# A vision tower in one kernel: bias products of the last expert layer placed first, and its end worked by token halves

### What does this kernel compute?

```python
up = jnp.einsum('td,edh->teh', xt, Wup) + bup
gate = jnp.einsum('td,edh->teh', xt, Wgate) + bgate
h = jax.nn.silu(up) * gate * fs[:, :, None]
out = jnp.einsum('teh,ehd->td', h, Wdown) + fs @ bdown
...
h = _layernorm(h + _L1_ffn_ref(h, ...), axis=-1)
```

### What does the change do?

The four bias matmuls come ahead of all pairs and open the accumulators. They go by chunk with the two halves next to each other; the first half's uses rows 0 to 63 of the array, the second's rows 64 to 127. Pairs 0 to 27 go as before. Of pairs 28 to 31 first the first half's 24 matmuls come, then the second half's 24, with the turning of the first half's three tiles between pairs 29 and 30. The end (residual, turning, statistics, scale) follows by half; each turned tile has a bank of its own. ScalarE scales tiles 0, 1, 2 and 5, VectorE tiles 3 and 4, and the stores go in the order 0, 1, 2, 3, 5, 4.

```diff
@@ -42,8 +42,9 @@
 EPS = 1e-5
 NEG = -1e30
 CYCLES = 3
-DVE_TILES, ACT_TILES = (0, 1, 2, 3), (4, 5)
-STORES = (0, 4, 1, 5, 2, 3)
+DVE_TILES, ACT_TILES = (3, 4), (0, 1, 2, 5)
+STORES = (0, 1, 2, 3, 5, 4)
+LAST = 4
 WU = 2 * XP
 WS = 4
 HS = 4
@@ -326,6 +327,7 @@
         s_o_psum = sem("s_o_psum")
         s_o_ready = sem("s_o_ready")
         s_ones_ready = sem("s_ones_ready")
+        s_nmr_ready = sem("s_nmr_ready")
         s_u_psum = sem("s_u_psum")
         s_r_ready = sem("s_r_ready")
         s_mean_psum = sem("s_mean_psum")
@@ -475,6 +477,10 @@
         def values_of(layer):
             return hb if layer == 0 else ha
 
+        def result(i):
+
+            return ps[0:TT, (4 + i) % 8, 0:E]
+
         def pass_io(cy):
 
             return [(hb, res), (res, xc), (xc, res)][cy]
@@ -865,35 +871,43 @@
 
             pe.wait_ge(s_fs_ready, 1)
             pe.wait_ge(s_ld_misc, 48)
+            def down(p, half):
+
+                for c in range(EC):
+                    for w_part, h_part in ((0, 0), (0, 1), (1, 0)):
+                        ins = pe.matmul(ps[:, 2 * half + c, 0:HALF],
+                                        w_parts[:, (WU + p) % WS, w_part, c * P:(c + 1) * P],
+                                        h_parts[:, p % HS, h_part, hs_(half)],
+                                        start=False, stop=(p == XP - 1 and w_part == 1))
+                return ins
+
+            def turn_result(half):
+
+                pe.wait_ge(s_y_ready, half + 1)
+                for i in range(half * TTN // 2, (half + 1) * TTN // 2):
+                    for c in range(EC):
+                        ins = pe.transpose(result(i)[:, c * P:(c + 1) * P], res[:, c, i * TT:(i + 1) * TT], ident)
+                    ins.then_inc(s_yt_psum, 1)
+
+            for c in range(EC):
+                for half in range(2):
+                    pe.matmul(ps[:, 2 * half + c, 0:HALF], bdown[NX * half:NX * half + NX, c * P:(c + 1) * P],
+                              fst[NX * half:NX * half + NX, :], start=True, stop=False)
             for p in range(XP):
                 pe.wait_ge(s_whi_ready, WU + p + 1)
                 pe.wait_ge(s_wlo_ready, WU + p + 1)
                 pe.wait_ge(s_hhi_ready, p + 1)
                 pe.wait_ge(s_hlo_ready, p + 1)
-                for half in range(2):
-                    for c in range(EC):
-                        for w_part, h_part in ((0, 0), (0, 1), (1, 0)):
-                            ins = pe.matmul(ps[:, 2 * half + c, 0:HALF],
-                                            w_parts[:, (WU + p) % WS, w_part, c * P:(c + 1) * P],
-                                            h_parts[:, p % HS, h_part, hs_(half)],
-                                            start=(p == 0 and w_part == 0 and h_part == 0), stop=False)
-                        if p == XP - 1:
-                            ins = pe.matmul(ps[:, 2 * half + c, 0:HALF],
-                                            bdown[NX * half:NX * half + NX, c * P:(c + 1) * P],
-                                            fst[NX * half:NX * half + NX, :], start=False, stop=True)
-                    if p == XP - 1:
-                        ins.then_inc(s_y_done, 1)
-                if p < XP - 1:
-                    ins.then_inc(s_y_psum, 1)
-
-            for i in range(TTN):
-                if i % (TTN // 2) == 0:
-                    pe.wait_ge(s_y_ready, 2 * i // TTN + 1)
-                for c in range(EC):
-                    ins = pe.transpose(ps[0:TT, 4 + i // 2, (i % 2) * E + c * P:(i % 2) * E + (c + 1) * P],
-                                       res[:, c, i * TT:(i + 1) * TT], ident)
-                if i % 2:
-                    ins.then_inc(s_yt_psum, 1)
+                ins = down(p, 0)
+                if p < XP - LAST:
+                    down(p, 1).then_inc(s_y_psum, 1)
+            ins.then_inc(s_y_done, 1)
+            for p in range(XP - LAST, XP):
+                if p == XP - LAST // 2:
+                    turn_result(0)
+                ins = down(p, 1)
+            ins.then_inc(s_y_done, 1)
+            turn_result(1)
 
 
         @block.scalar
@@ -1176,14 +1190,17 @@
                 if AHEAD <= p + 1 < XP:
                     split_weights(WU + p + 1)
             act.preload_act_table_set(LOG_EXP)
-            act.wait_ge(s_ag_ready, TTN)
-            act.activation(sdf[:], ag[:, :, 1], ACT.Ln, bias=C("eps", TT)).then_inc(s_ln_ready, 1)
-            act.wait_ge(s_ln_ready, 7)
-            act.activation(rsf[:], sdf[:], ACT.Exp, scale=-0.5).then_inc(s_rsf_ready, 1)
-            act.wait_ge(s_rsf_ready, 2)
-            for i in ACT_TILES:
-                act.activation(ofin[:, i], ps[0:TT, 4 + i // 2, (i % 2) * E:(i % 2 + 1) * E], ACT.Identity,
-                               bias=nmr[:, i:i + 1], scale=rsf[:, i:i + 1]).then_inc(s_out_act_ready, 1)
+            for half in range(2):
+                mine = slice(half * TTN // 2, (half + 1) * TTN // 2)
+                act.wait_ge(s_ag_ready, (half + 1) * TTN // 2)
+                act.activation(sdf[:, mine], ag[:, mine, 1], ACT.Ln, bias=C("eps", TT)).then_inc(s_ln_ready, 1)
+                act.wait_ge(s_ln_ready, 7 + half)
+                act.activation(rsf[:, mine], sdf[:, mine], ACT.Exp, scale=-0.5).then_inc(s_rsf_ready, 1)
+                act.wait_ge(s_nmr_ready, half + 1)
+                for i in ACT_TILES:
+                    if i // (TTN // 2) == half:
+                        act.activation(ofin[:, i], result(i), ACT.Identity, bias=nmr[:, i:i + 1], scale=rsf[:, i:i + 1])\
+                           .then_inc(s_out_act_ready, 1)
 
 
         @block.gpsimd
@@ -1651,23 +1668,25 @@
                     weigh_hidden(q + LEAD - HEAD)
                 split_hidden(q)
             for half in range(2):
+                first = half * TTN // 2
+                mine = slice(first, first + TTN // 2)
                 v.wait_ge(s_y_done, half + 1)
                 v.tensor_tensor(res[:, :, hs_(half)], ps[:, 2 * half:2 * half + 2, 0:HALF], ha[:, :, hs_(half)], ALU.add)\
                  .then_inc(s_y_ready, 1)
-            for i in range(TTN + 1):
-                if i < TTN:
-                    v.wait_ge(s_yt_psum, i // 2 + 1)
-                    v.bn_stats(bn[:, i], ps[0:TT, 4 + i // 2, (i % 2) * E:(i % 2 + 1) * E]).then_inc(s_bn_ready, 1)
-                if i >= 1:
-                    v.wait_ge(s_bn_ready, i)
-                    v.bn_aggr(ag[:, i - 1], bn[:, i - 1]).then_inc(s_ag_ready, 1)
-            v.wait_ge(s_rsf_ready, 1)
-            v.wait_ge(s_ag_ready, TTN)
-
-            v.scalar_tensor_tensor(nmr[:], ag[:, :, 0], -1.0, rsf[:], ALU.mult, ALU.mult).then_inc(s_rsf_ready, 1)
+                for i in range(first, first + TTN // 2 + 1):
+                    if i < first + TTN // 2:
+                        v.wait_ge(s_yt_psum, i + 1)
+                        v.bn_stats(bn[:, i], result(i)).then_inc(s_bn_ready, 1)
+                    if i > first:
+                        v.wait_ge(s_bn_ready, i)
+                        v.bn_aggr(ag[:, i - 1], bn[:, i - 1]).then_inc(s_ag_ready, 1)
+                v.wait_ge(s_rsf_ready, half + 1)
+                v.wait_ge(s_ag_ready, first + TTN // 2)
+                v.scalar_tensor_tensor(nmr[:, mine], ag[:, mine, 0], -1.0, rsf[:, mine], ALU.mult, ALU.mult)\
+                 .then_inc(s_nmr_ready, 1)
             for i in DVE_TILES:
-                v.tensor_scalar(ofin[:, i], ps[0:TT, 4 + i // 2, (i % 2) * E:(i % 2 + 1) * E], ag[:, i, 0:1],
-                                rsf[:, i:i + 1], ALU.subtract, ALU.mult).then_inc(s_out_ready, 1)
+                v.tensor_scalar(ofin[:, i], result(i), ag[:, i, 0:1], rsf[:, i:i + 1], ALU.subtract, ALU.mult)\
+                 .then_inc(s_out_ready, 1)
 
 
 # ---- launch: one core; kernel() only lays the inputs out ----
```

### What does the profiler show before the change?

One profiled execution on the slowest core, in us unless ns is written; L12 is line 12 of the kernel. 1 busy time (PEld: TensorE's weight loads), 2 busy tenths in 40 slices (PEclk: granted clock), 3 DMA queues, 4 the chain that ended last, 5 costly groups with the idle time before them and its releaser, 6 DMA issues.

```text
span 361.2 us, 6631 instructions
## 1 busy us (share of the span) xinstructions
PE 321.5 (89%) x2561; PEld 270.1 (75%) x2561; DVE 218.1 (60%) x441; ACT 181.6 (50%) x359; POOL 140.1 (39%) x170
## 2 busy tenths in 40 slices
PE   4989979878988797898779999999999899999991
PEld 3866657655554475676479999989999799899971
DVE  0024489641345578654347997866268889974515
ACT  1114566535444485554446666555554556556611
POOL 0000124100000017621257899878866456554400
PEclk9999989999899999579989999999999999999997
DMA  7999900030000000000000000000399993000002
GB/s 250 437 458 405 412 24 3 3 116 2 0 0 0 2 0 2 1 2 3 3 0 0 3 0 2 0 3 2 83 230 225 228 230 72 0 2 3 0 2 65
DMA packets 8606, 29.52 MB, mean 82 GB/s; under 512 B 1600, under 2 KB 2816, under 8 KB 8192
## 3 DMA queue, kind: packets, MB, share of 16 engines
q1 hardware_dynamic: 8576, 29.10, 25.7%
HBM read 28.36 MB, written 0.74 MB: 81 GB/s over the span
## 4 chain that ended last, share of the span: by engine, by line
PE 61%; DVE 18%; DMA 7%; issue 5%; ACT 5%; SPq 1%; POOL 0%; DVEq 0%; ACTq 0%
PE ps L856 19%; PE ps L876 9%; DMA tmp<-fs_dram 5%; PE ps L501 4%; PE ps L489 4%; PE ps L734 3%; DVE into L1638 2%; PE ps L667 2%; PE ps L638 2%; PE ps L519 2%; PE ps L609 2%; DVE h_parts L1622 2%; PE ps L659 2%; PE ps L742 2%; PE ps L556 2%
## 5 line engine op out<-in xcount | busy, mean ns | idle before, releaser
L856 PE MATMUL ps<-parts 128*128 128x288 f32 x768 | 106.4, 299 | 4.6 <-POOL parts L1239 2.2
L856 PEld LDWEIGHTS ps<-parts 128*128 128x128 f32 x768 | 103.9, 190 | 6.2 <-ACT parts L933 4.2
L1233 POOL TENSOR_TENSOR parts<-into,parts 128x256 fp32r<-128x256 f32 x64 | 50.7, 809 | 27.7 <-ACT parts L933 27.4
L876 PE MATMUL ps<-h_parts,parts 128*128 128x288 f32 x384 | 52.9, 297 | 1.2 <-DVE h_parts L1622 0.6
L876 PEld LDWEIGHTS ps<-h_parts,parts 128*128 128x128 f32 x384 | 51.3, 188 | 3.2 <-issue 2.4
L1207 POOL TENSOR_TENSOR xr<-ha,cst 128x216 f32<-128x216 f32 x16 | 9.5, 613 | 81.0 <-ACT ha L949 65.4
L1233 POOL TENSOR_TENSOR parts<-wdown,parts 128x256 fp32r<-128x256 f32 x32 | 28.3, 885 | 24.8 <-ACT parts L933 24.8
L1168 ACT ACTIVATE qt<-ps,bup 128x576 f32<-128x576 f32 x32 | 23.8, 742 | 23.5 <-PE ps L856 23.4
L1622 DVE TENSOR_TENSOR h_parts<-into,h_parts 128x576 fp32r<-128x576 f32 x32 | 28.6, 900 | 11.3 <-ACT h_parts L1153 11.3
L1256 POOL TENSOR_TENSOR into<-qt,hb 128x576 f32<-128x576 f32 x22 | 31.8, 1446 | 7.2 <-ACT hb L1171 7.2
L933 ACT ACTIVATE parts<-into 128x256 fp32r<-128x256 f32 x64 | 26.0, 410 | 6.4 <-PE ps L856 6.4
(11 more groups left out here) (222 smaller groups left out, 517.3 us busy)
## 6 DMA issues: line engine op xcount, KB each, us to landing
tmp<-fs_dram SPq DMA_DIRECT2D x18, 288.0 KB, 11.5
wdown<-wdown_in SPq DMA_DIRECT2D x1, 4096.0 KB, 36.4
big<-patches_in SPq DMA_DIRECT2D x3, 576.0 KB, 8.0
cx<-fs_dram SPq DMA_DIRECT2D x6, 288.0 KB, 10.2
xc<-fs_dram SPq DMA_DIRECT2D x4, 288.0 KB, 11.0
psb<-fs_dram SPq DMA_DIRECT2D x4, 288.0 KB, 12.3
into<-wa_in SPq DMA_DIRECT2D x2, 512.0 KB, 7.8
into<-wa_in SPq DMA_DIRECT2D x1, 1024.0 KB, 4.8
```

The costliest lines, as they stand in the source:

```text
L856: ins = pe.matmul(ps[:, 4 + 2 * (u % 2) + half, 0:HALF], w_parts[:, u % WS, w_part, k * P:(k + 1) * P], x_part[:, k, hs_(half)], start=(k ...
L876: ins = pe.matmul(ps[:, 2 * half + c, 0:HALF], w_parts[:, (WU + p) % WS, w_part, c * P:(c + 1) * P], h_parts[:, p % HS, h_part, hs_(half)] ...
L1233: pool.tensor_tensor(w_parts[:, u % WS, 1], w_, w_parts[:, u % WS, 0].bitcast(F32), ALU.subtract)\
```

### How long did it take before?

| what | us |
|---|---|
| median of 3 runs (361.84 to 363.2) | 363.18 |
| the profiled execution, its own time | 363.47 |
| span of its trace | 361.2 |
| busy: PE / DVE / ACT / POOL | 321.5 / 218.1 / 181.6 / 140.1 |
| matmuls of the down projection (384) | 52.9 |
| their idle time before, by the page | 1.2 |

### What did the forecast say?

TensorE was taken to bound the kernel where the change acts. Terms: -3.3 (end biases) + 1.2 (front biases) + 1.2 (turning) - 2.2 (behind the last matmul) = -3.1 us, so 360.1 us, range 358.6 to 361.7.

### Faster or slower?

Faster: a run takes 1.5% less time than it did.

The changed kernel took 357.54 us (median of 4 runs, 355.95 to 365.22) against 362.51 us before (4 runs, 360.82 to 363.2; a fourth has joined the three of the table above). Some executions fall in a slower state with a lower granted clock, 365.22 us here; the medians of this document are over all runs, the ratios leave such runs out. The ratio is 0.9854 with a 95% interval of 0.981 to 0.9899, so 3.7 to 6.9 us were gained, 1.0 to 1.9%: clear of zero, but under 2%. The prediction was 360.1 us with a range from 358.6 to 361.7: the right side, by too little, and outside the range. The profiled execution took 357.41 us, with a span of 355.1 us against 361.2 us.

The account below looks back on a forecast made before the run.

Parts of the forecast that it names:

- Biases taken from the end: Between 347.60 and 352.12 us: the four biases cost 3.3 us there, 0.68 us each plus the slower triples behind them.
- Biases added at the front: Ahead of all pairs: 2.9 us one after another, about 1.4 if row groups overlap; 1.2 us net, between 0.5 and 2.
- Part of the front absorbed: Somewhat after the front biases: VectorE, busy all of 8 us, holds TensorE back by 0.7 us, absorbing part of their cost.
- Turning three tiles amid the pairs: Between pairs 29 and 30: half of 1.78 us plus two changes of kind at about 0.2, so 1.2 us added.
- Gain behind the last matmul: At the end: statistics 1.25 us less, turning 0.4 more, three stores instead of six 1.4 less; together 2.2 us gained.
- The feared stall: First-half burst: waits for late hidden parts lower TensorE's clock, the last 24 matmuls double to 6.4 us; time 365.0 us.

### Why was the prediction right in its direction and wrong in its size?

The change made the kernel faster, from 362.51 to 357.54 us, where 360.1 us was forecast. The main cause is that four bias matmuls left the end of the down projection, where they cost 3.3 us scattered among matmuls of another kind, for its start, where they stand side by side and only 0.4 us of them reaches the end. The second cause is that the first token half's residual and statistics now run under the second half's matmuls, and that its stores start (348.79 us) before the second half has been turned, 1.4 us net. Counted from the last operation ahead of the change (VectorE's last gate operation) to the end, the trace became 4.33 us shorter, 61.11 instead of 65.44 us. With the biases placed first and nothing else changed it was 62.56 us (2.88 gained), with the end worked by halves and the biases left in the last pair 63.96 us (1.48 gained).

Point by point, the forecast against the stages of the traces:

- **Biases taken from the end: 3.3 us forecast, 3.31 measured** (32.41 us instead of 35.72, from TensorE's restart at pair 12 to the last matmul, with the biases placed first and nothing else changed). Right, counting the slowed matmuls behind each bias.
- **Biases added at the front: 1.2 us net forecast, 0.38 measured.** This is the step that failed most. The forecast read the 0.68 us of a bias as its length wherever it stands, and made 2.9 us of four, or 1.4 if two row groups overlapped; with part of it absorbed it counted 1.2. But most of the 0.68 was the change between kinds of matmul on either side. Next to each other the four took 1.17 us, the same within 0.01 us with the two row groups alternating or not, and also when they were left at the end side by side (1.18 us). Run twice at the front they took 0.97 us more, so one bias is 0.24 us of work, while each cost 0.83 us at the end.
- **Part of the front absorbed: 0.7 us forecast, 0.79 measured** (1.17 - 0.38). The reason was right: from pair 4 to pair 12 VectorE needs 1.9 us for a pair where TensorE needs 1.6, so TensorE has to wait for it, 0.46 us at pair 8 and 0.60 us at pair 12 before, and only at pair 12 after. VectorE itself came 0.33 us later at pair 4, because ScalarE's high part for pair 4 waited for pair 0's slot (ScalarE stood idle 2.54 us, until 296.89 us). That the sizes agree is in part luck: some 0.2 us of the gap that the forecast read lay in the wait at pair 12, which stayed. The room is used up: when the biases were run twice, the added 0.97 us arrived whole, as 0.98 us.
- **Turning three tiles amid the pairs: 1.2 us forecast, 0.62 measured** (36.34 us against 35.72 for the same stage, with the end worked by halves and the biases left in the last pair). The step that failed is the price of a bias's change of kind, 0.2 us on either side, put on top of half the old turning (which makes 1.3 us; the forecast wrote 1.2). The six transposes with both changes fill 0.57 us: no weight load came late on either side of them, as it does around a bias (the last section shows the rows), and the old turning's 1.78 us held a wait for the second residual, 0.31 us.
- **Gain behind the last matmul: 2.2 us forecast, 2.02 measured** (7.06 us instead of 9.08).
- **The feared stall did not come.** The forecast's strongest way to the other side was that the first half's last 24 matmuls, which ask for a pair every 0.8 us, would wait for hidden parts and TensorE's clock would fall. The chain after runs from 316.89 us through 216 matmuls, the burst among them, without a wait, at 0.134 us each, and the granted clock was 1.00 in every stretch from 306 to 348 us.

So the terms make -3.31 + 0.38 + 0.62 - 2.02 = -4.33 us, not -3.1 us. Of the 2.6 us by which the forecast missed, these terms are 1.2, the front 0.8 of it and the turning 0.6, less 0.2 of the gain at the end. Another 0.7 us is that the median of before, from which the forecast started, went from 363.18 to 362.51 us with a fourth run, and the last 0.6 us lie in the scatter of whole runs; for neither had the forecast a term. With the terms as measured it would have been 358.9 us from its own start, inside its range, and 358.2 us from 362.51, just below it. The other 1.77 us by which the two spans differ arose ahead of any changed instruction, in the scatter that unchanged code shows: the same event came at 295.76 and 295.03 us in two traces of the kernel before, and between 293.00 and 295.78 us in six changed kernels. The interval of the ratio, 3.7 to 6.9 us, holds 4.33 us; no more than that is shown to belong to the change.

The Trainium skill, "TensorE: Matmul & The Clock Gate", Part 3 ("Packing small matmuls — row/col tiling"), says that matmuls on different row groups of the array run concurrently. The runs here give no sign of it for this pattern: alternating the two groups of 64 rows and ordering by group took 1.17 and 1.18 us, where by that rule alternating should have been the shorter. The page's figures are for 32-row tiles, which no run here tries.

### What carries over to other kernels?

Price a few odd instructions by what the engine loses around them, not by their own rows, and try them side by side before trying them elsewhere: four matmuls cost 3.3 us scattered and 1.2 us together, in the same place. Work put where another engine sets the pace is free only up to the wait that it replaces; doubling it shows where that ends (here 0.8 us of the first 1.2 us were free, and nothing of the next 1.0). When unchanged code scatters by more than the effect, cut the traces at events around the change and compare stages: they agreed to 0.1 us where ratios of whole times carried about 1.5 us either way.

### What did the runs show of the hardware that was not expected?

A dip of TensorE's clock far ahead of the change moves the moment at which the changed part begins. In the kernel before, the ten microseconds from 90 to 100 us, long ahead of the change, were granted 0.83 of full speed on the mean, so partly the lower of its two levels, 1.2 instead of 2.4 GHz; in the kernel after, 1.00. The rows by stretches, first of before, then of after (us, busy PE, PEld, DVE, ACT, POOL, then the granted clock, DMA share, GB/s):

```profile
90.00:100.00 10.00, 8.96 (x30) 5.29 (x30) 3.18 (x9) 4.62 (x13) 0.00 (x0) 0.83 0.00 0
```

```profile
90.00:100.00 10.00, 8.91 (x34) 5.25 (x35) 4.95 (x13) 4.99 (x13) 0.00 (x0) 1.00 0.00 0
```

The kernel after with the biases ordered by half dipped to 0.83 as well, but from 100 to 110 us, and the kernel before run again from 90 to 100 us; the one with the biases first alone did not dip in either. In the chain, a group of four matmuls that took 1.24 us after took 1.93 us in the trace of before, with the same gap of 2.9 us ahead of it:

```profile
92.63 1.93 PE ps L734 x4
```

```profile
91.86 1.24 PE ps L740 x4
```

For the same instructions the two traces were 0.78 us apart ahead of the dip (86.12 and 85.34 us) and 2.37 us behind it (122.40 and 120.03 us); by VectorE's last gate operation 1.77 us were left. In the four traces with a dip between 90 and 110 us that operation began at 294.94 to 295.78 us, in the four without at 293.00 to 293.99 us. What decides whether the clock dips is not settled: the code up to there is the same in all of them.

A plain fp32 matmul record over 64 rows ran in half the time of one over 128 rows: 0.97 us for eight more bias records, 0.12 us each, against 0.243 us each in the patch projection of the kernel before, which also has 288 columns:

```profile
14.06 7.78 PE ps L501 x32
```

What makes a bias costly among the pairs goes, in the traces, with how much of the array it uses and not with its number type. The weight loads of the kernel before, first around a bias (64 of the array's 128 rows; idle time of the weight load in brackets):

```profile
347.53 0.29 PEld L881 LDWEIGHTS ps<-fst,bdown 64*128 64x128 f32 x2 [0.17 <-issue]
348.21 0.43 PEld L876 LDWEIGHTS ps<-h_parts,parts 128*128 128x128 f32 x3 [0.39 <-issue]
```

Then around another plain fp32 matmul, over all 128 rows, that stands alone in the same way among split matmuls of the up and gate projections (L856):

```profile
251.43 0.32 PEld L823 LDWEIGHTS ps<-tmp,cst 128*128 128x128 f32 x2
251.80 2.29 PEld L856 LDWEIGHTS ps<-parts 128*128 128x128 f32 x16
```

Here neither load came late, and the matmul took 0.50 us in the chain, for twice the work of a bias, which cost 0.83 us with the slowed matmuls behind it. Nor did a load come late around the six transposes amid the pairs, over 128 rows too. A plain fp32 matmul over 128 rows but only 64 columns (L802) has late loads again, 0.16 us ahead of it and 0.44 us behind it. No run changes the rows alone, so this is an observation and not a shown cause.
